# Mamba's decays from prefix sums spread over the partitions by DMA, with one exponential per head

## The edit

`SLH`, the scaled triangles, and their matmuls go. TensorE's `sums` gets a third matmul, which gives the running sums of all 4 tiles x 4 heads as 16 rows of 128. VectorE copies these to `CT`; a DMA stores them to DRAM, and two DMAs read them back, each half of the 2048 values to all 128 partitions, into `EXF`, which holds the whole quad. ScalarE takes for each head an exponential of 128 columns in place, with minus the running sum of the row as bias. What lies above the diagonal may be large, so `mix` also takes the minimum with 1. `sums` and `exp_b` move from the start of step k to the end of step k-1.

```diff
         xs_of = [nc.dram_tensor(f"xs{i}", (PAIRS[c] * SLOTS, P), F32, kind="Internal").ap() for i, c in enumerate(STORE)]
+        cum_d = [nc.dram_tensor(f"cum{i}", (1, QT * HEADS * P), F32, kind="Internal").ap() for i in range(2)]
         ys_of = [nc.dram_tensor(f"ys{i}", (PAIRS[c] * SLOTS, P), F32, kind="Internal").ap() for i, c in enumerate(STORE)]
...
         SZ = [at("m", [QT, 256]) for _ in range(2)]
-        SLH = [at("m", [HEADS, P]) for _ in range(2)]
-        EX = [at("m", [HEADS, P]) for _ in range(QT)]
+        CT = at("m", [P])[0:QT * HEADS, :]
+        EXF = at("m", [QT * HEADS * P])
+        EX = [EXF[:, i * HEADS * P:(i + 1) * HEADS * P].rearrange("p (h l) -> p h l", h=HEADS) for i in range(QT)]
         MT = [at("m", [HEADS, P]) for _ in range(2)]
...
         DA = [at("m", [16]) for _ in range(2)]
-        C3 = at("m", [48])
+        C3 = at("m", [64])
         E3 = [at("m", [48]) for _ in range(2)]
...
+            def spread_rows(k):
+
+                half = QT * HEADS * P // 2
+                sp.wait_ge(m_ct, k + 1)
+                sp.dma_start(cum_d[k % 2].rearrange("a (b c) -> (a b) c", c=P), CT).then_inc(m_cd, DMAS)
+                sp.wait_ge(m_cd, DMAS * (k + 1))
+                wait(sp, m_mt, QT * k)
+                for i, landed in enumerate((m_bc0, m_bc1)):
+                    sp.dma_start(EXF[:, i * half:(i + 1) * half],
+                                 cum_d[k % 2][:, i * half:(i + 1) * half].to_broadcast([P, half])
+                                 ).then_inc(landed, DMAS)
+
             for f in range(2):
...
                         if f == 1:
+                            for k in range(QUADS):
+                                spread_rows(k)
                             sp.wait_ge(tiles_known, c + 1)
...
-            def decay(k, u, i):
-
-                hold(m_da, k + 1)
-                hold(m_r, QT * k + i - 1)
-                pool.tensor_tensor(SLH[i % 2], rep(TRI, HEADS), bc(DA[u][:, 4 * i:4 * i + 4], P), ALU.mult
-                                   ).then_inc(m_sl, 1)
-
             def norm_h(k, u):
...
                 v = 1 - u
-                if now:
-                    decay(k, u, 3)
                 if k == QUADS - 2:
...
                     softplus_b(k + 1, v)
-                    decay(k + 1, v, 0)
-                    decay(k + 1, v, 1)
-                    decay(k + 1, v, 2)
...
             def exp_r(k, i):
-                act.wait_ge(m_r, QT * k + i + 1)
-
-                wait(act, m_mt, QT * (k - 1) + i + 1)
-                act.activation(EX[i].rearrange("p h l -> p (h l)"), (psR, psX)[i % 2][:, :], ACT.Exp).then_inc(m_ex, 1)
+                act.wait_ge((m_bc0, m_bc1)[i // 2], DMAS * (k + 1))
+                act.wait_ge(m_c3, k + 1)
+                for h in range(HEADS):
+                    last = act.activation(EX[i][:, h, :], EX[i][:, h, :], ACT.Exp,
+                                          bias=C3[:, 48 + 4 * i + h:49 + 4 * i + h])
+                last.then_inc(m_ex, 1)
...
                 act.wait_ge(m_c3, k + 1)
-                act.activation(E3[u], C3, ACT.Exp).then_inc(m_e3, 1)
+                act.activation(E3[u], C3[:, 0:48], ACT.Exp).then_inc(m_e3, 1)
...
                     xt_(k, 0)
-                    exp_b(k, u)
                 if ahead:
...
                 if ahead:
+                    exp_b(n, v)
                     exp_r(n, 0)
...
-                    pe.wait_ge(m_ex, QT * QUADS)
+                    pe.wait_ge(m_xc, QT * QUADS)
                     pe.wait_ge(m_xt, QT * QUADS)
...
                     pe.wait_ge(m_s, QT * (ROUTE_AT + m // 2) + 3)
+                    pe.wait_ge(m_c3, ROUTE_AT + m // 2 + 2)
+                    pe.wait_ge(m_ct, ROUTE_AT + m // 2 + 2)
                 if c == 4:
...
                 pe.wait_ge(m_da, k + 1)
-
-                wait(pe, m_s, QT * k)
+                wait(pe, m_c3, k)
+                wait(pe, m_ct, k)
+
+                wait(pe, m_s, QT * (k - 1) + 3)
                 pe.matmul(psS[:, 256:272], TRI, DA[u], start=True, stop=True)
-                pe.matmul(psS[:, 272:288], ONE, DA[u], start=True, stop=True).then_inc(m_col, 1)
+                pe.matmul(psS[:, 272:288], ONE, DA[u], start=True, stop=True)
+                pe.matmul(psS[0:QT * HEADS, 352:480], DA[u], TRI, start=True, stop=True).then_inc(m_col, 1)
...
-                wait(pe, m_ex, QT * k - 1)
+                wait(pe, m_xc, QT * k)
                 for t in taps:
...
-            def decay(k, i):
-
-                pe.wait_ge(m_sl, QT * k + i + 1)
-                if i == 0:
-
-                    pe.wait_ge(m_xc, QT * k + QT)
-                elif i == 1:
-
-                    wait(pe, m_xt, QT * k)
-                else:
-                    pe.wait_ge(m_ex, QT * k + i - 1)
-                R = (psR, psX)[i % 2]
-                pe.matmul(R[:, :], LOW, SLH[i % 2].rearrange("p h l -> p (h l)"), start=True, stop=True).then_inc(m_r, 1)
-
             def chunk_a(k, u, i):
...
                     pe.wait_ge(m_xc, QT * k + QT)
-
-                    pe.wait_ge(m_ex, QT * k + QT)
                 wait(pe, m_xt, I)
...
                     pe.wait_ge(m_c3, k + 1)
+                if i == 3 and k + 1 < QUADS:
+
+                    pe.wait_ge(m_c3, k + 2)
+                    pe.wait_ge(m_ct, k + 2)
                 wait(pe, m_s, I)
...
                     up_b(k - 3, 3)
-                if now:
-                    sums(k, u)
                 if ahead:
...
                     conv(n, v, (2, 3))
+                    sums(n, v)
                 if back2:
...
                     turn_g(k, 2)
-                if ahead:
-                    decay(n, 0)
                 if now:
                     out_proj(k, 1)
-                if ahead:
-                    decay(n, 1)
                 if back2:
                     up_b(k - 2, 2)
-                if ahead:
-                    decay(n, 2)
                 if now:
                     out_proj(k, 2)
-                if ahead:
-                    decay(n, 3)
                 if k == CHAIN_AT:
...
                 dve.wait_ge(m_col, k + 1)
+                wait(dve, m_ex, QT * k)
+                wait(dve, m_e3, k)
+                wait(dve, m_cd, DMAS * k)
+                dve.tensor_copy(CT, psS[0:QT * HEADS, 352:480]).then_inc(m_ct, 1)
                 link(dve.tensor_copy(C3[:, 0:32], psS[:, 256:288]))
-                dve.tensor_tensor(C3[:, 32:48], C3[:, 16:32], C3[:, 0:16], ALU.subtract).then_inc(m_c3, 1)
+                own.mark(dve.tensor_scalar(C3[:, 48:64], C3[:, 0:16], -1.0, None, ALU.mult))
+                link(dve.tensor_tensor(C3[:, 32:48], C3[:, 16:32], C3[:, 0:16], ALU.subtract))
+                dve.sem_inc(m_c3, 1)
...
                 wait(dve, m_y, I - 1)
-                dve.tensor_tensor(MT[i % 2], EX[i], rep(XT[i % 2][:, 384:512], HEADS), ALU.mult
-                                  ).then_inc(m_mt, 1)
+                dve.scalar_tensor_tensor(MT[i % 2], EX[i], 1.0, rep(XT[i % 2][:, 384:512], HEADS), ALU.min, ALU.mult
+                                         ).then_inc(m_mt, 1)
...
                     gated(k - 3, 3)
-                if now:
-                    sums(k)
                 if third:
...
                     weigh_w(k, u, 3)
+                if ahead and n > 0:
+                    sums(n)
                 if ahead:
...
                 if k == -1:
+                    sums(0)
                     norms(BEGIN[1], SIZE[1])
```

More of the change, by code:

```diff
@@ L313, in macaron @@
          m_nw, m_h, m_hn, m_hT, m_ht, m_ga, m_up, m_sg, m_at, m_dn, m_xh, m_fx, m_set, m_sqh, m_alog, m_diag, m_wT,
-         m_wt, m_fold, m_cw, m_hist, m_tap) = (
+         m_wt, m_fold, m_cw, m_hist, m_tap, m_ct, m_cd, m_bc0, m_bc1) = (
             sem("m_" + n) for n in
             ("un unT ut ip xr z sz cvd cvp xc va ee rd da col c3 e3 sl tx r xt cm ex xd xw mt y st s u gy gt gc o sq seed"
-             " nw h hn hT ht ga up sg at dn xh fx set sqh alog diag wT wt fold cw hist tap").split())
+             " nw h hn hT ht ga up sg at dn xh fx set sqh alog diag wT wt fold cw hist tap ct cd bc0 bc1").split())
         block = ctx.enter_context(nc.Block())
```

## The computation

```python
dt = softplus(dt + dt_bias)
A = -exp(A_log)
# ssd(x * dt, A * dt, B, C): A is cut into chunks, one row for each head
def segsum(a):
    cs = cumsum(a, axis=-1)
    ss = cs[..., :, None] - cs[..., None, :]
    return where(tril(ones((T, T), bool)), ss, -inf)
A_cs = cumsum(A, axis=-1)
L = exp(segsum(A))
Y_diag = einsum('bcln,bcsn,bhcls,bcshp->bclhp', C, B, L, x)
decay_states = exp(A_cs[..., -1:] - A_cs)
```

## Where the time went without the edit

| what | before |
|---|---|
| time, median of 3 (lowest, highest) | 1440.04 us (1439.64, 1443.01) |
| the profiled execution: its time, its span | 1441.6 us, 1439.7 us |
| busy over the span: TensorE, VectorE, ScalarE, GpSimd | 1276.9, 985.9, 842.5, 759.4 us |
| the same in 700.0 to 740.6 us, about one quad | 39.33, 33.16, 25.11, 17.68 us |
| granted TensorE clock there | 1.00 |
| share of the 16 DMA engines there | 0.00 |

### Profiler output for the unedited kernel

The page is one execution under the profiler, slowest core; times in us unless marked ns, Lnnn a source line. Parts: engine busy times, 40 slices in busy tenths (PEclk is TensorE's granted clock), DMA queues, the critical chain, the costliest instruction groups (busy, mean ns, idle before and its releaser), DMA issues. The chain is left out here.

```text
span 1439.7 us, 32308 instructions
## 1 busy us (share of the span) xinstructions
PE 1276.9 (89%) x8731; PEld 1072.4 (74%) x8732; DVE 985.9 (68%) x3045; ACT 842.5 (59%) x2127; POOL 759.4 (53%) x1111
## 2 busy tenths in 40 slices
PE   4599999999777789999999999989888999999990
PEld 4499999999545465666766777667656899999990
DVE  7744554777467889888888778988655745545664
ACT  4256666666445556665667767656464566666650
POOL 0776657274145545665354343336672374577765
PEclk9999999999879999999999999999999999999995
DMA  9553434343000000000000000000111243343435
GB/s 343 230 168 104 109 107 123 86 123 100 27 15 16 9 7 16 16 15 1 1 1 1 2 1 1 1 2 15 71 48 41 74 118 97 110 121 117 123 108 165
DMA packets 119334, 101.97 MB, mean 71 GB/s; under 512 B 13601, under 2 KB 107809, under 8 KB 118689
## 3 DMA queue, kind: packets, MB, share of 16 engines
q1 hardware_dynamic: 102816, 66.82, 15.2%
q0 software_dynamic: 16384, 33.59, 7.9%
HBM read 49.50 MB, written 50.86 MB: 70 GB/s over the span
## 5 line engine op out<-in xcount | busy, mean ns | idle before, releaser
L458 POOL DMA_INDIRECT xs<-arena,pos x256 | 247.4, 967 | 166.3 <-DVE pos L1616 90.1
L470 POOL DMA_INDIRECT arena<-ys,pos x256 | 246.5, 963 | 145.8 <-issue 76.0
L1115 PE MATMUL bank<-arena 128*128 128x128 f32 x2432 | 298.7, 276 | 2.5 <-ACT arena L727 2.5
L1140 PE MATMUL bank<-W,arena 128*128 x2432 | 297.9, 276 | 1.7 <-DVE arena L1684 1.7
L1115 PEld LDWEIGHTS bank<-arena 128*128 128x128 f32 x2432 | 285.4, 193 | 3.9 <-ACT arena L727 3.9
L1140 PEld LDWEIGHTS bank<-W,arena 128*128 128x128 f32 x2432 | 285.0, 193 | 2.0 <-issue 1.9
L1684 DVE TENSOR_SCALAR arena<-bank,arena 128x128 f32<-128x128 f32 x608 | 171.2, 344 | 144.7 <-PE bank L1115 102.9
L736 ACT ACTIVATE arena<-W 128x516 f32 x304 | 177.1, 641 | 66.5 <-ACT arena L742 35.8
L742 ACT ACTIVATE arena<-bank,arena 128x128 f32<-128x128 f32 x608 | 172.5, 374 | 2.5 <-PE bank L1115 2.5
L727 ACT ACTIVATE arena<-bank 128x256 f32<-128x256 f32 (+1 forms) x152 | 62.1, 408 | 160.9 <-PE bank L1099 122.5
L1704 DVE TENSOR_TENSOR arena<-bank,B 128x128 f32<-128x128 f32 x304 | 73.9, 285 | 68.8 <-PE bank L1140 64.9
(11 more groups left out here) (286 smaller groups left out, 2350.8 us busy)
## 6 DMA issues: line engine op xcount, KB each, us to landing
arena<-xs SPq DMA_DIRECT2D x152, 128.0 KB
ys<-arena SPq DMA_DIRECT2D x152, 128.0 KB
W<-w2p SPq DMA_DIRECT2D x2, 2048.0 KB, 10.7
xs<-arena SPq DMA_DIRECT2D x1, 4096.0 KB, 28.9
xs<-arena,pos POOLq DMA_INDIRECT x256, 2.2
arena<-ys,pos POOLq DMA_INDIRECT x256, 2.6
xs<-arena SPq DMA_DIRECT2D x1, 3584.0 KB, 13.8
out<-X SPq DMA_DIRECT2D x6, 512.0 KB, 7.0
```

What stands on the lines that cost most here:

```text
L458: pool.indirect_dma_start(out=xs[c], out_offset=bass.IndirectOffsetOnAxis(ap=pos[g][:, w, t:t + 1], axis=0), in_=xn_tile(c, t), in_offset= ...
L470: pool.indirect_dma_start(out=rows[:, w, :], out_offset=None, in_=ys[c], in_offset=bass.IndirectOffsetOnAxis(ap=pos[c % GROUPS][:, w, t:t ...
L1115: last = pe.matmul(psHid[par][a][:, h * P:(h + 1) * P], w1c[2 * r + a][:, h * P:(h + 1) * P], xT[par][:, a * P:(a + 1) * P], start=True, s ...
L1140: last = pe.matmul(psOut[par][:, a * P:(a + 1) * P], Hh[par][:, h, a * P:(a + 1) * P], W2[:, ds(e[a], 1), h, :], start=(h == 0), stop=(h = ...
```

## A guess before measuring

TensorE was taken as busy for nearly all of a 40 us quad, with other engines taking its gain back: 1.5 + 1.2 + about 0.7 less 1 is 2.4 us a quad, fifteen times about 36 us, so 1474 us, range 1432 to 1512.

## Measured

The edit cost 3.6% of the run time.

The changed kernel took 1494.2 us (median of 4, 1487.87 to 1495.49) against 1441.5 us before: slower, ratio 1.0357, 95% interval 1.0327 to 1.0387, about 52 us. The profiled execution took 1495.49 us, with a span of 1493.6 us.

The account below looks back on a forecast made before the run.

Parts of the forecast that it names:

- the removed matmuls are worth 3.4 us of TensorE and 0.5 us of waiting a quad: TensorE, each quad: eight decay matmul instructions go, 3.4 us, with about 0.5 us of waiting for ScalarE.
- TensorE idles 1.1 us for the step sizes, and the gates start 1.5 us later: TensorE behind the convolution: waits about 1.1 us for GpSimd's step sizes; with the sums, gate matmuls start 1.5 us later.
- the exponentials delay the square, the gating and the down projection by 1.2 us: ScalarE: slow exponentials ahead of the square VectorE awaits hold up gating, down projection and chunk 1 by about 1.2 us.
- the two transfers cost 0 to 2 us, about 0.7: Sums to exponentials by DMA: first half lands near 733 to 734 against an exponential at 730.6, 0 to 2 us more.
- 1 us comes back on VectorE: VectorE operations no longer stretched by GpSimd's triangles: 1 us less a quad.
- fifteen quads at 2.4 us: Mamba stage: a net loss of 2.4 us a quad, fifteen times, about 36 us, so 1474 us.

## Afterwards

### Why the kernel became slower, and where the prediction was right and wrong

The main cause is ScalarE's work in one stretch of each quad (four tiles of 128 positions, 16 quads). Between the last gate's activation and the copy of the next quad's chunk 0 ScalarE now does sixteen exponentials of 128 columns with a bias from a tile, one every 0.30 us, 4.9 us a quad, in place of four of 512 columns, 2.2 us. Two results stand behind or among them: the square that VectorE needs before it can gate the last block and release the down projection, and the copy of chunk 0. With the exponentials alone made wide and without bias the changed kernel took 1463.7 us in place of 1494.2: 30 of 52 us. With only the bias left out it took 1474.3. With the small exponentials and a bias put into the kernel before, it took 1455.7 in place of 1442.9: the cause costs 13 us by itself, and more once the other parts of the change have used up the slack. Some 8 us more came back with the sums moved behind the gates. With the squares also put first the kernel took 1450.9 us, 8 us above the kernel before, and what these last 8 us are stays open.

- Forecast: the removed matmuls are worth 3.4 us of TensorE and 0.5 us of waiting a quad, but other engines take it back. Right in its direction. The matmuls and that wait are gone, but over the fifteen quads from the first finished to the last TensorE's busy time only fell from 34.9 to 34.5 us a quad, as more of the others ran at half clock (68.3 us of the fifteen quads against 13.7), and its idle time rose from 2.6 to 5.9 us. TensorE was 94% busy before (540 to 1010 us), yet the time was set by a chain that passed through ScalarE and VectorE with about a microsecond to spare.
- Forecast: TensorE idles 1.1 us for the step sizes, and the gates start 1.5 us later. The idle time was 1.11 us; the gates came 2.1 us late, since the three sums took the rest. But counting it as a cost of every quad was not borne out: the sums moved behind the gates won nothing while the exponentials were slow (1497.0 us), and about 8 us once they were wide (1456.3 against 1463.7). In the profiled executions 6.9 us of that came before the first quad was finished, and 0.6 us in the fifteen quads after it.
- Forecast: the exponentials delay the square, the gating and the down projection by 1.2 us. The mechanism was right and the size too small. VectorE's wait for the square went from 1.02 to 4.23 us in the quad shown, the down projection started 2.3 us later, and making the exponentials wide gave 1.8 us a quad back. The prediction followed only the square. With the squares put first the time stayed at 1494.2 us: VectorE then waited up to 8.4 us for the copy of chunk 0 behind the sixteen exponentials, the fifteen quads gained 6.5 us, and the filling of the stage (the time up to the first quad's finish) lost 7.8 us.
- Forecast: the two transfers cost 0 to 2 us, about 0.7. Wrong. The store was followed by the broadcasts after 1.4 us and they landed in 4.6 us, near 753 us, ahead of the first exponential at 755.97. One exponential waited for a transfer in the whole run, 5.0 us. The 7.0 us of another transfer of the same size was a poor stand-in.
- Forecast: 1 us comes back on VectorE, which GpSimd's triangles no longer stretch. The operations did shorten, two of the convolution from 2.19 to 1.54 us and the third from 1.41 to 0.75, but VectorE then waited longer for ScalarE, and no run shows such a gain at the end.
- Forecast: fifteen quads at 2.4 us. The fifteen quads lost 43.1 us, 2.9 each, and the filling of the stage lost another 10.7 us, which the sum left out. That is why 1474 was forecast and 1494 measured, in the forecast direction and inside the range of 1432 to 1512. Why the filling lost 10.7 us was only in part tested: in one profiled execution each, 3.8 us of it came back with the wide exponentials and 6.9 us more with the later sums.
- That the 2.4 us came near the 2.9 was partly luck. Of the sum only the 1.2 us for the exponentials was borne out in the steady quads, and it was too small; the 1.5 us for the step sizes and the 0.7 us for the transfers stood where more of the exponentials' cost should have been, and the 1 us taken off did not come back.
- Not foreseen: the clock. In the quad shown TensorE idled 3.05 us, the granted clock fell to half (1.2 of 2.4 GHz), and the down projection took 6.71 us in place of 3.74. Extra matmuls in that gap brought the down projections back to 277 ns an instruction and the kernel only to 1489.1 us, and the intervals of the two ratios overlap. The extra matmuls took 3.0 us a quad themselves, also where there was no gap, so the clock's own price stays open.

The price of a small activation can be read from the trace: 386 ns with a bias from a tile, 293 ns without, at 128 columns. The Trainium skill, "ScalarE: Activation LUTs", section "What ACT_TABLE_LOAD costs", states a fixed 186 ns and 0.833 ns a column, about 93 ns more for each operand taken per partition, and that neighbours overlap by about 93 ns. The trace agrees: that gives 386 and 293 ns, and intervals of 0.29 and 0.20 us against the 0.30 and 0.21 us measured.

For the clock, the Trainium skill, "TensorE: Matmul & The Clock Gate", section "What's actually happening", states that the throttled clock is the default and activity releases it. The trace agrees in the main: of the eight quads in which TensorE stood idle for 2.8 to 3.5 us before the down projection, seven had a slowed one (5.2 to 6.8 us in place of 3.74), and where the gap was filled it took 3.7 to 3.8 us in every quad.

### What to carry to other kernels

An engine that is 94% busy need not be the one that sets the time: follow the last wait through a whole turn of the loop, and see how much slack each engine on that turn has. Before moving work from one engine to another, count the receiver's instructions and not its columns: four activations of 128 columns with a bias took 1.22 us where one of 512 took 0.57. Where two waits lie side by side, undoing one may show nothing: the later sums alone gave 1497.0 us against 1494.2, and 8 us once the exponentials were wide. Undo the longer first, then the second again, and look separately at the filling of the stage and at its steady part.

### What the runs showed of the hardware that was not expected

- A bias taken from a tile made an exponential of 128 columns 93 ns longer (386 against 293 ns), and eight in a row took 2.43 us against 1.69. Out of a bank and without a bias, eight took 1.47 us.
- Two DMAs that spread one row of 4 KB each out of DRAM over all 128 partitions, 512 KB each, landed 4.6 us after their issue (median of 32). The bytes read from HBM rose from 49.5 to 66.3 MB, which is 32 times 512 KB: as if each partition's copy of the row had been read anew.
- The stage, up to its last quad's finish, spent 153.6 us at half clock against 54.6 before, more than half of it (85.3 us) before the first quad was finished. With the gap before the down projection filled it was 109.2 us, for a gain of perhaps 5 us, the added matmuls' own time included. A stop of 0.85 us before the down projection, in the last three quads, was followed by no slowed one (3.84 us).
